# First stages of a conditioned recurrence reordered: mixed W2 loads, gelu earlier, base copied into PSUM by ScalarE, state products early

### What does this kernel compute?

```python
# x is (2, 1024, 256), cond (2, 256), D = 256, RANK = 8
ae = layernorm(cond, ln_g, ln_b)
h = gelu(ae @ w1 + b1)
xw = h @ w2 + b2                              # w2 is (256, 4096) fp32
x_a, x_b = halves of xw, each as (2, 256, 8)
layer = base_layer + einsum('bdr,bkr->bdk', x_a, x_b)
y = x + (x + einsum('btc,bco->bto', x, layer))
h_t = tanh(h_(t-1) @ Wh + y_t @ Wx + b)       # 1024 steps, h_0 = cond
out = y + h
```

### What was edited?

The W2 loads become seven: two of 512 KB, two of 1 MB, one of 512 KB and two of 256 KB; the vectors of the layer norm are issued by ScalarE, and b2 comes in four rows and is put into the sum of products in PSUM before them. On ScalarE the gelu stands behind the first W2 cast instead of the third, and x's copy and high part move there from VectorE. The base no longer goes through PSUM by TensorE's identity products: TensorE writes zeros there early, and ScalarE copies the fp32 base over them. The products of the first state with Wh are added to the first input products, so that the first step is one set of tanh on that sum; y is finished in two halves, and the layer's high parts and the copy of y go between the first steps. The diff, cut to its core:

```diff
...
+        W2_LOADS = [(0, 0, P), (1, 0, P), (0, P, 3 * P), (1, P, 3 * P), (0, 3 * P, 4 * P),
+                    (1, 3 * P, 3 * P + P // 2), (1, 3 * P + P // 2, 4 * P)]
...
             sync.dma_start(cond_r[:, :], cond).then_inc(s_cond, 16)
+            sync.dma_start(vec_r[2 * NM:3 * NM, :], b1.rearrange("(m p) -> m p", p=P)).then_inc(s_vec, 16)
             load_w2(0)
-            for n, v in enumerate((ln_g, ln_b, b1)):
-                sync.dma_start(vec_r[n * NM:(n + 1) * NM, :], v.rearrange("(m p) -> m p", p=P)).then_inc(s_vec, 16)
             sync.dma_start(w1_f[:, :, :], w1.rearrange("(k p) n -> p k n", p=P)).then_inc(s_w1, 16)
-            load_w2(1)
-            sync.dma_start(x_in[:, :], x_rows[0:BLOCK]).then_inc(s_xload, 16)
-            for n in range(2, len(W2_PIECES)):
+            sync.dma_start(b2_q[:, :], b2.rearrange("(q n) -> q n", q=4)).then_inc(s_b2, 16)
+            for n in range(1, len(W2_LOADS)):
                 load_w2(n)
+                if n == 2:
+                    sync.dma_start(x_in[:, :], x_rows[0:BLOCK]).then_inc(s_xload, 16)
...
+            def state_products(todo, h):
+                for pw, mo, ki in todo:
+                    last = nc.tensor.matmul(pre[A][:, mo, 0:NB], wh_s[:, pw, ki, mo * P:(mo + 1) * P], h[:, 0, ki, :],
+                                            start=False, stop=True, skip_group_check=True)
+                return last
...
+            for bb in range(NB):
+                for k in range(NM):
+                    marked = nc.tensor.matmul(pre[B][:, bb, k * D:(k + 1) * D], ident16[:, :], zeros, start=k == 0,
+                                              stop=True, skip_group_check=True)
+            marked.then_inc(s_mark, 1)
...
-            for bb in range(NB):
-                for pw in range(2):
-                    nc.tensor.matmul(pre[B][:, bb, :], ident16[:, :], base_s[:, pw].rearrange("p k n -> p (k n)"),
-                                     start=pw == 0, stop=True, skip_group_check=True)
...
+            input_products(A, [product for product in INPUT if product[1] is None])
+            pe.wait_ge(s_hi, 2)
+            pe.wait_ge(s_hpre[A], NM)
+            state_products([(0, mo, ki) for mo, ki in TILES], h_pre)
+            pe.wait_ge(s_hlo[A], 1)
+            state_products([(0, mo, ki) for mo, ki in TILES], h_lo)
+            pe.wait_ge(s_split, 3)
+            state_products([(1, mo, 0) for mo in range(NM)], h_pre)
+            pe.wait_ge(s_yhi0, 1)
+            input_products(A, [product for product in INPUT if product[1] is not None and product[3] == 0])
+            pe.wait_ge(s_ylo0, 1)
+            input_products(A, [product for product in INPUT if product[1] is not None and product[3] == 1])
+            pe.wait_ge(s_split, 4)
+            for mo in range(NM):
+                state_products([(1, mo, 1)], h_pre).then_inc(s_presum[A], 1)
+            pe.wait_ge(s_basein, 1)
...
+            def layer_high(bb, k):
+                act.wait_ge(s_laysum, bb + 1)
+                nc.scalar.copy(lay_s[:, 0, bb, k, :], pre[B][:, bb, k * D:(k + 1) * D]).then_inc(s_layhi, 1)
...
+            def first_step():
+                act.wait_ge(s_seed[0], 1)
+                for m in range(NM):
+                    give_pre(1, m, pre[A][:, m, 0:NB], ACT.Tanh, 1.0 / SCALE)
...
+                    if first and u < NM * NB:
+                        layer_high(u // NM, u % NM)
+                    if first and u == 6:
+                        act.wait_ge(s_yrest, 1)
+                        nc.scalar.copy(y_cur[:, :, :, :].rearrange("p t m b -> p (t m b)"),
+                                       y_new[:, :, :, :].rearrange("p t m b -> p (t m b)"))
...
-            for n in range(3):
-                w2_high(n)
+            w2_high(0)
             act.wait_ge(s_hmm, 1)
...
-            for n in range(3, len(W2_PIECES)):
+            for n in range(1, len(W2_PIECES)):
                 w2_high(n)
+                if n == 5:
+                    act.wait_ge(s_xturn, 1)
+                    nc.scalar.copy(cols(x_f[:, :, :, :]), p_w[:, 0:P]).then_inc(s_xfree, 1)
+                    nc.scalar.copy(x_s[:, 0], p_w[:, 0:P].rearrange("p (t m b) -> p m b t", m=NM, b=NB)).then_inc(s_xhi0, 1)
...
+            act.wait_ge(s_mark, 1)
+            for bb in range(NB):
+                placed = nc.scalar.copy(pre[B][:, bb, :], base_f[:, :, :].rearrange("p k n -> p (k n)"))
+            placed.then_inc(s_basein, 1)
...
-            for bb in range(NB):
-                act.wait_ge(s_lmm, bb + 1)
-                nc.scalar.copy(lay_s[:, 0, bb].rearrange("p k n -> p (k n)"), pre[B][:, bb, :]).then_inc(s_layhi, 1)
+            first_step()
+            layer_high(0, 0)
             half_block(A, first=True)
...
-                if n == 4:
-                    keep_x()
-                    split_x_high()
-                    split_x_low()
+                if n == 5:
+                    dve.wait_ge(s_xhi0, 1)
+                    nc.vector.tensor_sub(x_s[:, 1], px, x_s[:, 0]).then_inc(s_xsplit, 1)
...
+            chain_step(A, 0)
+            low(wx_s, wx_f, 0, 1)
             dve.wait_ge(s_abcol, 1)
...
+            low(wx_s, wx_f, 1, 1)
...
+            low(wh_s, wh_f, 0, 2)
+            dve.wait_ge(s_ymm, 1)
+            linked(y_new0(A))
+            y_high0(A)
+            dve.wait_ge(s_yhi0, 1)
+            y_low0(A, s_ylo0)
+            low(wh_s, wh_f, 1, 2)
+            y_new0(B).then_inc(s_link, 1)
+            dve.sem_clear(s_ymm)
+            dve.wait_ge(s_presum[A], NM)
+            for par in (1, 0):
                 seed(A, par)
-            keep_y()
...
```

More of the change, by code:

```diff
@@ L93, in cond_recurrence @@
         w2_s = sb("w2_s", [P, 2, NM, 2 * D * RANK], F16)
-        ab_sum = sb("ab_sum", [P, 4, RANK, NB])
-        b2_c = sb("b2_c", [P, 4, RANK])
+        b2_q = sb("b2_q", [4, P * RANK])
         ab_f = sb("ab_f", [P, 4, NB, RANK])
@@ L121, in cond_recurrence @@
         s_cond, s_vec, s_w1, s_b2, s_base = sem("s_cond"), sem("s_vec"), sem("s_w1"), sem("s_b2"), sem("s_base")
-        s_w2 = [sem(f"s_w2_{n}") for n in range(4 * NM)]
+        s_w2 = [sem(f"s_w2_{n}") for n in range(7)]
         s_wh, s_wx, s_b, s_bw = sem("s_wh"), sem("s_wx"), sem("s_b"), sem("s_bw")
@@ L163, in cond_recurrence @@
         s_fill = sem("s_fill")
+        s_b2turn, s_b2seed = sem("s_b2turn"), sem("s_b2seed")
+        s_xhi0, s_yhi0, s_ylo0, s_yrest = sem("s_xhi0"), sem("s_yhi0"), sem("s_ylo0"), sem("s_yrest")
+        s_laysum, s_mark, s_basein = sem("s_laysum"), sem("s_mark"), sem("s_basein")
         s_seed = [sem("s_seed0"), sem("s_seed1")]
@@ L177, in cond_recurrence, with piece @@
         s_own = sem("s_own")
-        W2_PIECES = [(q, k) for q in range(4) for k in range(NM)]
-        def tile_of_ab(q):
-            return slice(q * P * RANK, (q + 1) * P * RANK)
+        W2_LOADS = [(0, 0, P), (1, 0, P), (0, P, 3 * P), (1, P, 3 * P), (0, 3 * P, 4 * P),
+                    (1, 3 * P, 3 * P + P // 2), (1, 3 * P + P // 2, 4 * P)]
+        W2_PIECES = [(0, 0, 0, P), (1, 0, 1, P), (2, 1, 0, P), (2, 2, 0, P), (3, 1, 1, P), (3, 2, 1, P), (4, 3, 0, P),
+                     (5, 3, 1, P // 2), (6, 3, 1, P)]
+        def piece(n):
+            load, q, k, end = W2_PIECES[n]
+            d = slice(end - P // 2 if n >= 7 else 0, end)
+            return load, q, k, d, slice((q * P + d.start) * RANK, (q * P + d.stop) * RANK)
         x_rows = x.rearrange("b t (m p) -> t m b p", p=P)
@@ L218, in load_w2 @@
             def load_w2(n):
-                q, k = W2_PIECES[n]
-                sync.dma_start(w2_f[:, k, tile_of_ab(q)], w2[k * P:(k + 1) * P, tile_of_ab(q)]).then_inc(s_w2[n], 16)
+                k, d0, d1 = W2_LOADS[n]
+                part = slice(d0 * RANK, d1 * RANK)
+                sync.dma_start(w2_f[:, k, part], w2[k * P:(k + 1) * P, part]).then_inc(s_w2[n], 16)
             sync.dma_start(cond_r[:, :], cond).then_inc(s_cond, 16)
+            sync.dma_start(vec_r[2 * NM:3 * NM, :], b1.rearrange("(m p) -> m p", p=P)).then_inc(s_vec, 16)
             load_w2(0)
-            for n, v in enumerate((ln_g, ln_b, b1)):
-                sync.dma_start(vec_r[n * NM:(n + 1) * NM, :], v.rearrange("(m p) -> m p", p=P)).then_inc(s_vec, 16)
             sync.dma_start(w1_f[:, :, :], w1.rearrange("(k p) n -> p k n", p=P)).then_inc(s_w1, 16)
-            load_w2(1)
-            sync.dma_start(x_in[:, :], x_rows[0:BLOCK]).then_inc(s_xload, 16)
-            for n in range(2, len(W2_PIECES)):
+            sync.dma_start(b2_q[:, :], b2.rearrange("(q n) -> q n", q=4)).then_inc(s_b2, 16)
+            for n in range(1, len(W2_LOADS)):
                 load_w2(n)
+                if n == 2:
+                    sync.dma_start(x_in[:, :], x_rows[0:BLOCK]).then_inc(s_xload, 16)
             sync.dma_start(base_f[:, :, :], base.rearrange("(k p) n -> p k n", p=P)).then_inc(s_base, 16)
@@ L258, in _ @@
             nc.gpsimd.memset(b_w[:, :], 0.0).then_inc(s_ones, 1)
[L259 removed]
```

(189 more changed lines are left out.)

3 lines of the change are left out of this document (1 added, 2 removed).

### What did one profiled run look like?

How to read it: one execution, slowest core, us unless ns; L and a number is a source line. 1 busy time by engine, 2 the same in 40 slices (tenths; PEclk the granted TensorE clock), 3 DMA queues, 4 the chain that set the end, 5 groups by cost and what they waited for, 6 DMA issues and landing times.

```text
span 762.8 us, 45964 instructions
## 1 busy us (share of the span) xinstructions
PE 689.1 (90%) x18799; PEld 622.8 (82%) x18799; DVE 282.3 (37%) x1543; ACT 498.6 (65%) x5143; POOL 7.5 (1%) x19
## 2 busy tenths in 40 slices
PE   4899999999999999999999999999999999999997
PEld 4688888888888888888888888888888888888886
DVE  6533333333333333333333333333333333333332
ACT  6566666666666666666666666666666666666665
POOL 3000000000000000000000000000000000000000
PEclk9755555555555555555555555555555555555555
DMA  8000000000000000000000000000000000000000
GB/s 284 6 7 9 11 11 9 12 6 9 11 12 9 11 7 9 11 11 9 11 7 9 11 11 9 11 9 7 11 11 9 11 11 5 11 11 9 7 7 6
DMA packets 12285, 12.36 MB, mean 16 GB/s; under 512 B 1813, under 2 KB 11056, under 8 KB 12080
## 3 DMA queue, kind: packets, MB, share of 16 engines
q1 hardware_dynamic: 11984, 9.45, 4.3%
q0 software_dynamic: 96, 0.02, 0.0%
HBM read 7.36 MB, written 2.10 MB: 12 GB/s over the span
## 4 chain that ended last, share of the span: by engine, by line
PE 77%; ACT 19%; issue 2%; DMA 1%; DVE 0%; SPq 0%; DVEq 0%; another core or an unknown queue 0%
PE acc L330 49%; ACT h_pre L498 19%; PE pre L330 14%; PE pre L310 4%; PE p_w L294 4%; PE p_w L289 2%; PE p_w L284 1%; PE acc L414 1%; DMA w_f<-w_dram 1%; PE pre L307 1%; PE pre L440 0%; PE p_w L435 0%; SPq L220 0%; SPq L225 0%; SPq L228 0%
## 5 line engine op out<-in xcount | busy, mean ns | idle before, releaser
L330 PE MATMUL acc<-h_pre,wh_s 128*128 128x2 f16 x8192 | 384.7, 168 | 58.6 <-DVE acc L626 0.7
L498 ACT ACTIVATE h_pre<-pre 128x2 f16<-128x2 f32 x2046 | 240.8, 170 | 249.2 <-PE pre L330 249.2
L330 PEld LDWEIGHTS acc<-h_pre,wh_s 128*128 128x128 f16 x8192 | 301.5, 106 | 122.2 <-ACT h_pre L498 105.8
L631 DVE TENSOR_TENSOR h_lo<-p_f,h_pre 128x4 f16<-128x4 f32 x1024 | 165.3, 161 | 460.6 <-ACT p_f L504 456.0
L330 PE MATMUL pre<-h_rnd,wh_s 128*128 128x2 f16 x4092 | 270.2, 170 | 0.0
L330 PE MATMUL acc<-h_lo,wh_s 128*128 128x2 f16 x4096 | 257.5, 167 | 0.0
L330 PEld LDWEIGHTS pre<-h_rnd,wh_s 128*128 128x128 f16 x4092 | 190.7, 108 | 0.0
L330 PEld LDWEIGHTS acc<-h_lo,wh_s 128*128 128x128 f16 x4096 | 189.2, 106 | 0.1
L508 ACT ACTIVATE h_f<-acc 128x4 f32<-128x4 f32 x1024 | 186.4, 182 | 0.5 <-PE acc L330 0.5
L506 ACT ACTIVATE h_rnd<-acc 128x4 f16<-128x4 f32 x1022 | 172.8, 169 | 0.0
L504 ACT ACTIVATE p_f<-acc 128x4 f32<-128x4 f32 x1023 | 161.6, 158 | 0.0
(11 more groups left out here) (90 smaller groups left out, 145.0 us busy)
## 6 DMA issues: line engine op xcount, KB each, us to landing
w_f<-w_dram SPq DMA_DIRECT2D x8, 512.0 KB, 7.2
x_in<-x_dram SPq DMA_DIRECT2D x32, 64.0 KB, 2.4
out_dram<-o_row SPq DMA_DIRECT2D x64, 32.0 KB, 2.0
w_f<-w_dram SPq DMA_DIRECT2D x1, 256.0 KB, 5.0
base_f<-base_dram SPq DMA_DIRECT2D x1, 256.0 KB, 9.4
wh_f<-wh_dram SPq DMA_DIRECT2D x1, 256.0 KB, 9.6
wx_f<-wx_dram SPq DMA_DIRECT2D x1, 256.0 KB, 9.9
cond_r<-cond_dram SPq DMA_DIRECT2D x1, 2.0 KB
```

Source lines behind the costliest of these rows:

```text
L330: return nc.tensor.matmul(dst, wh_s[:, pw, ki, mo * P:(mo + 1) * P], h[:, par, ki, :], start=False, stop=True, skip_group_check=True)
L498: nc.scalar.activation(h_pre[:, n % 2, m, :], src, func, scale=scale).then_inc(s_hpre[(n // HALF) % 2], 1)
L631: nc.vector.tensor_sub(h_lo[:, par].rearrange("p m b -> p (m b)"), p_f[:, 0:COLS], h_pre[:, par].rearrange("p m b -> p (m b)")).then_inc(s ...
```

### What were the times without the change?

| what | value |
|---|---|
| time, median of 3 | 765.24 us (765.09 to 766.07) |
| the profiled execution's own time | 765.27 us |
| its span in the trace | 762.8 us |
| TensorE busy | 689.1 us (90%) |
| ScalarE busy | 498.6 us (65%) |
| VectorE busy | 282.3 us (37%) |
| granted TensorE clock, mean of the span | 0.518 |
| granted clock 0 to 20.5 us, 20.5 to 28 us, after 28 us | 1.00, 0.93, 0.50 |

### Faster or slower?

New time over old: 0.9975, so close to no change.

The changed kernel takes 763.21 us (median of 10 runs, 762.46 to 763.82) against 765.15 us for the kernel before in the same session: ratio 0.9975, 95% interval 0.9966 to 0.9984, about 1.9 us less. The profiled execution took 763.37 us with a span of 761.5 us.

A forecast was written before the change was run, and what follows sets the result against it. The prediction took W2's load together with VectorE to bound the prologue up to 20.46, the only part affected. With that stretch even, 2.6 us gained and 0.3 given back led to 762.8 us, between 761.0 and 764.4.

The forecast's parts named there:

- only the stretch ahead of the first step matters: Whole kernel: only the prologue changes, later steps stay at 0.71 us, so the end moves by what the first tanh moves.
- the W2 stretch stays even, within 1 us: Prologue up to the end of the W2 products at 20.46: between 1 us gained and 1 us lost.
- the 1 MB loads might make the end late: Strongest counter-case, W2 loads: last loads land late, VectorE's queue ends 2.5 us later, longer first steps on top, time 765.5 us.
- The stretch behind the W2 products: From the end of the W2 products to the first tanh, 8.0 us before: together 2.6 us gained.
- The base's identity products: Behind the W2 products: these 1.71 us go, of which about 1.3 kept the factors waiting.
- the first state's products and y in halves: Just before the first tanh: 0.6 us gained as the products are already in the sum, 0.3 from y in halves.
- Wx's low part: Behind the W2 products, where it stood in front of y: its 0.44 us go.
- The longer first steps: ScalarE between the first steps: four high parts of the layer and a copy of y give back 0.3 us.

The follow-up runs named there:

- variant with half products: The kernel before, its last W2 tile loaded, cast and split whole but multiplied in two halves of 64 columns: 766.27 us, ratio 1.0016.

### Why was the prediction right, and which terms were not?

The forecast was 762.8 us, faster, and 763.21 us came out, 1.9 us less than before. (Its terms, 2.6 us gained and 0.3 given back from 765.24, add up to 762.9.) The direction rests on a saving that was there. That the number came so near is luck: the stretch up to the end of the W2 products was missed by 2.7 us one way, the stretch behind it by 1.0 us the other way, and 0.45 us gained behind the first tanh, which the forecast did not have, made up part of the rest.

**That only the stretch ahead of the first step matters: nearly right.** The loop's steps are 0.713 us in both traces (median). The first tanh starts at 27.57 instead of 28.46. From there to the end of the span 733.91 us pass instead of 734.36, so 0.45 us of the gain lie behind it.

**That the W2 stretch stays even, within 1 us: wrong, and the largest miss.** The forecast reasoned that the loads and VectorE, which takes W2's low parts at 1.2 us a piece, bound this stretch before and after. VectorE's last low part did move little, from 19.75 to 20.21. The W2 products ended at 23.20 instead of 20.46. The cause is on TensorE, which the forecast did not price: the last tile became 32 products with 64 columns of weights in place of 16 with 128, and products into the same 64 rows of PSUM start 120 ns apart, those of 128 columns 60 ns. With the last tile's products made whole again, and nothing else, they ended at 20.64 and the kernel took 761.26 us, 1.95 us less than the changed kernel. With half products kept but the two halves in turn it took 761.86 us. In turn, a product of one half starts 6 ns behind one of the other, so that pairs cost 120 ns; in the changed kernel the halves stood one after the other and overlapped hardly at all.

The trace of before already told that VectorE was not the only bound: TensorE's 96 products up to 20.46 ran without a break, 60 ns each for 5.76 us, and ended only 0.7 us behind VectorE's last low part.

The traces fit both: a weight load of 64 columns took 217 ns where one of 128 columns took 171, and products of the two halves started 6 ns apart. That the loads took longer for that reason no run here shows.

**That the 1 MB loads might make the end late: not borne out.** VectorE's last low part came 0.46 us later, not 2.5. With whole products and W2 in eight loads of 512 KB the kernel took 761.11 us, with the mixed loads 761.26.

**The stretch behind the W2 products: right in kind, too small.** The forecast put 2.6 us; it fell by 3.63 us, from 8.00 to 4.37. The base's identity products were put at 1.3 of their 1.71 us, because in the kernel before the factors were ready only some 0.4 us after these products began; with them put back into the changed kernel the first tanh moved by 1.59 us and the time rose to 765.24 us, all of the gain. The other term too small was y to the first tanh: from the start of y's first instruction (25.43 before, 25.88 after) 3.03 us passed, now 1.69. The forecast had 0.9 for the first state's products and y in halves together; here they gave 1.34, read from the two traces, as no run takes either back. With the 0.44 put for Wx's low part that makes 3.4 of the 3.63 us.

**The longer first steps: right, and smaller.** Put at 0.3 us for the layer's high parts and the copy of y between the first steps. The tanh of the first four steps start 0.76, 0.76 and 0.71 us apart instead of 0.71, and the first 32 steps together are 0.12 us longer.

**The end was not looked at.** From the start of the last tanh to the end of the span 4.36 us pass instead of 4.67: three clears of semaphores are left out there, and the two waits that they stood behind are shorter by 0.3 us together. No run put them back alone.

**What the traces add up to.** The first tanh comes 0.90 us earlier (0.89 between the rounded starts). From the first tanh to the last 729.55 us pass instead of 729.69, 0.14 less in spite of the longer first steps: most blocks of 32 steps are 0.007 us shorter, and a few single steps differ by up to 0.21 us either way, which was traced to no cause. With the 0.31 at the end that is 1.35 us, the difference of the two profiled spans. The part behind the first tanh is steady: 734.36 and 734.35 us in the traces of the kernel before and of its variant with half products, 733.90 to 733.93 in those of the changed kernel and its four variants. So executions differ in the prologue: single ones start their last W2 cast up to 0.9 us apart with the same loads (16.82 in the kernel before, 17.72 in its variant). The median spans differ by 1.65 us (763.1 of 19 later executions of the kernel before, 761.45), which leaves 1.2 us for the first tanh in the median instead of the 0.9 of this pair. The median times differ by 1.94; the remaining 0.3 us lie outside the span and were not traced to anything.

So the main cause of the measured 1.9 us is a shorter stretch behind the W2 products, above all the base that no longer passes through TensorE (2.0 us of time when it alone is put back), less about 2 us that the half products of the last W2 tile took back.

### What carries over to other kernels?

Splitting the last piece of a pipeline shortens its tail only on the engines where half a piece costs half; price the split on each engine from rows of that shape, and where there are none, call the term open. Here half a cast took 0.63 us instead of 1.04 and half a subtraction 0.69 instead of 1.22, but two half-width products cost about three and a half times one whole product when issued half after half (3.4 us for the tile against 0.96), and twice when issued in turn. And when an engine is named as the bound of a stretch, ask what the change does to the next engine, which in this one ended only 0.7 us behind.

### What did the runs show that was not expected?

How the weights lie seems to price a product more than its size. W2's weights are read at every eighth fp16 element; products with 128 such columns, times 4 columns of input, start 60 ns apart, those with 64 of them 120 ns. The state's products, with 128 columns side by side, times 2 columns, start 27 ns apart in both traces, and so do the input products, times 32 columns. So the number of input columns is not what makes the difference; no run changed the layout alone.

The granted clock on record did not matter. The profile of before shows 1.00, the level of 2.4 GHz, up to 20.5 us, a mean of 0.93 from 20.5 to 28, and then 0.50, the level of 1.2 GHz, to the end. The mean of 0.93 puts the fall at about 27.0: 0.07 of 7.5 us is 0.5 us, and at half the clock that takes 1.0 us before 28. TensorE was busy 4.75 of the 7.50 us of that stretch. That of after shows 1.00 throughout. Steps and products are the same: a step is 0.713 us in both, a state product takes 168 ns on average before and 167 after, and a transposition of a result with 128 columns 407 ns in both. Of 19 executions of the kernel before, five had a mean granted clock of 0.518 and a median span of 762.9 us, fourteen had 1.0 and 763.3; of seven more, three had 0.518 and 763.3, four 1.0 and 763.05. The Trainium skill's page "TensorE: Matmul & The Clock Gate", section "What's actually happening", has the array run on half its pulses in the lower state; these rows show no product slowed by it.
